# Attention scores in four column strips instead of one product over the whole TensorE array

**Trace summary.** The page is one execution under the profiler, slowest core; times in us unless marked ns, Lnnn a source line. Parts: engine busy times, 40 slices in busy tenths (PEclk is TensorE's granted clock), DMA queues, the critical chain, the costliest instruction groups (busy, mean ns, idle before and its releaser), DMA issues.

```text
span 387.1 us, 8962 instructions
## 1 busy us (share of the span) xinstructions
PE 356.9 (92%) x2308; PEld 158.7 (41%) x2346; DVE 250.6 (65%) x699; ACT 301.9 (78%) x524; POOL 190.5 (49%) x291
## 2 busy tenths in 40 slices
PE   5788999998499999999999999999999999998796
PEld 5456423222034545454444545444444543421133
DVE  7997765781058833886268833886268834786386
ACT  1556788897278888888788888888888888899481
POOL 8436206777834344544454344543454342777720
PEclk9989999999799999999999999999999999999899
DMA  6665997251233424424244434424243202233201
GB/s 161 130 196 156 290 331 242 79 178 54 64 99 107 116 75 92 141 72 124 65 121 108 111 80 109 118 72 129 64 120 108 76 16 65 77 98 102 54 22 54
DMA packets 47480, 43.34 MB, mean 112 GB/s; under 512 B 5861, under 2 KB 41253, under 8 KB 47309
## 3 DMA queue, kind: packets, MB, share of 16 engines
q1 hardware_dynamic: 44493, 38.16, 35.2%
q0 software_dynamic: 2048, 4.20, 3.6%
q10 hardware_dynamic: 912, 0.66, 0.8%
HBM read 31.09 MB, written 12.10 MB: 112 GB/s over the span
## 4 chain that ended last, share of the span: by engine, by line
PE 66%; POOL 15%; DVE 9%; issue 6%; ACT 3%; POOLq 0%; ACTq 0%; DVEq 0%
PE ps L1308 25%; PE ps L1397 23%; PE ps L1340 9%; POOL xslot_dram L636 8%; POOL xn_cols L684 6%; PE ps L1354 4%; ACT probs L778 3%; DVE xn L846 2%; PE ps L1329 1%; DVE probs L903 1%; POOL v_aug L612 1%; PE ps L1212 1%; DVE st L824 1%; DVE ps L957 1%; PE ps L1206 1%
## 5 line engine op out<-in xcount | busy, mean ns | idle before, releaser
L778 ACT ACTIVATE probs<-ps 128x512 f32<-128x512 f32 x384 | 204.9, 604 | 33.4 <-DVE ps L957 24.9
L1397 PE MATMUL ps<-q_aug,k_aug 128*128 128x512 bf16 x475 | 145.8, 386 | 7.1 <-ACT probs L778 2.4
L1308 PE MATMUL ps<-probs,v_aug 128*32 128x512 f32 x1024 | 138.6, 614 | 11.2 <-POOL v_aug L612 10.5
L957 DVE SCALAR_TENSOR_TENSOR ps<-ps,ndelta,toep 128x256 f32<-128x256 f32 (+2 forms) x160 | 74.6, 513 | 46.7 <-PE ps L1397 45.7
L1397 PEld LDWEIGHTS ps<-q_aug,k_aug 128*128 128x128 bf16 x512 | 40.9, 98 | 132.7 <-ACT probs L778 90.8
L782 ACT ACTIVATE probs<-ps 128x1024 f32<-128x1024 f32 x64 | 64.2, 1023 | 25.0 <-PE ps L1397 24.2
L957 DVE SCALAR_TENSOR_TENSOR ps<-ps,toep 128x384 f32<-128x384 f32 (+2 forms) x160 | 65.5, 451 | 26.7 <-PE ps L1397 26.1
L650 POOL TENSOR_TENSOR room<-room,gv_sb 128x256 f32<-128x256 f32 x39 | 28.7, 736 | 58.2 <-ACT room L786 57.7
L612 POOL TENSOR_TENSOR v_aug<-v_all,bv_sb 128x32 f32<-128x32 f32 (+1 forms) x64 | 15.1, 260 | 63.4 <-PE ps L1308 61.3
L1308 PEld LDWEIGHTS ps<-probs,v_aug 128*32 128x32 f32 x1024 | 20.5, 108 | 61.3 <-issue 57.7
L636 POOL DMA_INDIRECT xslot_dram<-xn,slot x32 | 31.3, 977 | 27.9 <-DVE slot L1017 18.8
(11 more groups left out here) (139 smaller groups left out, 240.4 us busy)
## 6 DMA issues: line engine op xcount, KB each, us to landing
w_ring<-in_w_t SPq DMA_DIRECT2D x39, 256.0 KB, 2.8
q_aug<-parts_dram SPq DMA_DIRECT2D x144, 32.0 KB
k_aug<-parts_dram SPq DMA_DIRECT2D x48, 96.0 KB
toep<-ext_dram SPq DMA_DIRECT2D x4, 768.0 KB, 7.9
parts_dram<-room SPq DMA_DIRECT2D x8, 384.0 KB, 3.1
yslot_dram<-ytok SPq DMA_DIRECT2D x43, 64.0 KB, 1.7
xslot_dram<-hid SPq DMA_DIRECT2D x1, 2496.0 KB, 11.1
room<-xslot_dram SPq DMA_DIRECT2D x39, 64.0 KB, 2.1
```

The source lines that it names most:

```text
L778: act.activation(p[:, j2 * CHUNK:(j2 + 1) * CHUNK], ps[:, 2 * (h % 2) + j2, :], ACT.Exp, scale=QSCALE).then_inc(probs_ready, 1)
L957: last = dve.scalar_tensor_tensor(s, s, less, table, ALU.add, ALU.add)
L1308: last = mm(ps[32 * h:32 * h + VROW, PV_BANKS[c], :], v_aug[:, j, h, :], probs[:, (g % 2) * HG + h, j2 * CHUNK:(j2 + 1) * CHUNK], start=(j ...
L1397: mm(ps[:, 2 * (h % 2) + j2, :], k_aug[:, h, j * P:(j + 1) * P], q_aug[:, h, c * CHUNK:(c + 1) * CHUNK], start=True, stop=True).then_inc(s ...
```

**Starting point.**

| what | before |
|---|---|
| time, median of 3 | 388.28 us |
| span of the profiled execution | 387.1 us |
| TensorE matmul busy | 356.9 us (92%) |
| ScalarE busy | 301.9 us (78%) |
| VectorE busy | 250.6 us (65%) |
| GpSimd busy | 190.5 us (49%) |
| TensorE busy from 120 to 300 us | 44.69 to 44.74 us of each 45, granted clock 1.00 |
| TensorE busy from 80 to 120 us | 32.73 us of 40, granted clock 0.91 |
| TensorE busy from 345 to 370 us | 20.21 us of 25, granted clock 0.93 |
| chain from 329 to 360 us | GpSimd's gathers (L684), 0.95 us each |
| weight loads of one `attend` half | 0.16 us from 206.60, all eight |

**Reference program.**

```python
# x: (2, 1024, 128), 16 heads of 8 dimensions
xn = layernorm(x)
q, k, v = split(xn @ W_qkv + b_qkv)
scores = einsum('bihd,bjhd->bhij', q, k) / sqrt(8) + rel_bias[clip(i - j + 128, 0, 256)]
attn = softmax(scores)
att = einsum('bhij,bjhd->bihd', attn, v) @ W_out + b_out
# 8 experts, the best two of each token, DFF 256
g, u = xn @ W1[e] + b1[e], xn @ W2[e] + b2[e]
moe = sum over the two e of weight[e] * ((silu(g) * u) @ W3[e] + b3[e])
out = x + att + moe
```

**Patch.** Each bank of scores is made by four products, each with 32 keys as its weights, all with the same 512 columns of q, into the 32 partitions of the bank that belong to those keys. The semaphore is raised by the last of the four. Nothing else differs; a step with 8 products of scores has 32.

```diff
                         j = 2 * jp + j2
-                        mm(ps[:, 2 * (h % 2) + j2, :], k_aug[:, h, j * P:(j + 1) * P], q_aug[:, h, c * CHUNK:(c + 1) * CHUNK],
-                           start=True, stop=True).then_inc(scores_ready, 1)
+                        for strip in range(0, P, 32):
+                            last = mm(ps[strip:strip + 32, 2 * (h % 2) + j2, :], k_aug[:, h, j * P + strip:j * P + strip + 32],
+                                      q_aug[:, h, c * CHUNK:(c + 1) * CHUNK], start=True, stop=True, tile_position=(0, strip))
+                        last.then_inc(scores_ready, 1)
```

**Estimate beforehand.** TensorE was taken to bound the kernel from 120 to 328 us. Stagger of 0.08 and exposed loads of 0.16 us a step made 39 x 0.24 = 9.4 us, slower: 397.5 us; predicted 397 us, range 387 to 409.

**Outcome.** Slower: a run takes 1.9% more time than it did.

The kernel with the change takes 395.13 us (median of 4, 394.09 to 395.94) against 387.97 us (387.13 to 388.86) before, a ratio of 1.0186, 95% interval 1.0158 to 1.0214: slower by 7.2 us.

A forecast was written before the change was run, and what follows sets the result against it.

The forecast's parts named there:

- Strips run side by side: Scores in each expert-tile step: a wave of four bf16 strips should take about 0.22 us, a whole bank 0.216 us.
- 0.01 us a wave of four strips for staggered starts: Scores, 8 banks a step: staggered starts of the four strips add 0.01 us a wave, 0.08 us a step.
- Four switches a step, moved and not saved: Switches between whole array and strips go from around `attend` to around the expert's products, still four; 0.25 us moved.
- The fp32 load exposed on two places: Expert's first fp32 product behind a drain: its 0.191 us weight load, hidden before, costs 0.08 us each, 0.16 a step.
- The sum: All 39 steps with an expert tile: 0.24 us each, 9.4 us slower, giving 397.5 us.
- The other side: Drains at four switches 0.03 us cheaper each, fp32 load hidden: 4.7 us saved, 383.6 us; faster by over 0.3%: 0.17.

**Why the prediction was right, and which terms were off.**

Forecast were 397 us (387 to 409) and a slowdown; measured were 395.13 us against 387.97, ratio 1.0186 (1.0158 to 1.0214).

**Main cause.** TensorE bounds the kernel while the expert tiles run (it is busy 179.94 of the 180 us from 120 to 300 us), and each of the 39 steps with an expert tile switches four times between whole array and column strips. The change didn't alter that number; it moved the switches from around `attend`, the fp32 products of the probabilities and v, to around the expert's products. There strips are left towards an fp32 product, whose 128-column weight load then has nothing to hide under: 0.11 us, twice a step. Less 0.04 to 0.05 us saved each time on the switches themselves, a step takes 5.57 instead of 5.44 us. Shown by this: with only the bank directly ahead of the expert's products made whole again, and six of eight still in strips, the kernel took 386.96 us; with strips only in the four banks ahead of the expert's products it took 395.08 us; only in the four behind them, 387.54 us. Behind strips the first fp32 product's load starts with the product instead of 0.21 us ahead of it, and the longest product rose from 276 to 377 ns.

**Strips run side by side: right.** Four strips of 32 keys were to take 0.22 us, as one whole product. Two banks take 0.43 to 0.44 us in either form.

**0.01 us a wave of four strips for staggered starts: wrong, it is nought.** The step held 0.08 us for it, 3.1 us in all. Strips that follow strips gave no such cost: the scores ahead of `attend` take 0.44 us and `attend` itself 0.86, the streams alone.

**Four switches a step, moved and not saved: right in number, slightly off in size.** The prediction put 0.25 us on the pair of switches around `attend`; from start to start it cost 0.23 us (0.09 in, 0.14 out), and 0.02 us of the 0.14 stays when `attend` is entered from the whole array but followed by strips. It also took the 0.54 us of the chain of waits for the scores ahead of `attend`, where that chain has it on those behind; the sum doesn't depend on this. Between other neighbours a switch costs 0.09 to 0.10 us in and 0.09 to 0.11 out. The Trainium skill, page TensorEngine Tiling (Array Packing), section Key Properties, says that changing the tiling mode, and not merely the tile, drains TensorE. The traces agree that each change has a price: making just the one bank ahead of the expert's products in strips doubled the switches, lengthened the step to 6.06 us and the kernel to 413.07 us.

**The fp32 load exposed on two places: right, and the main term, but sized too low.** It was put at 0.08 us each. Measured were 0.11: the last expert products took 0.82 us behind strips and 0.71 behind a whole bf16 bank, both followed by strips. A second size: a short bf16 product put ahead of the fp32 ones in the kernel before, so that the load could no longer run under the scores, lengthened that piece by 0.11 us too, and not by the product's own 0.053. The Trainium skill, page TensorE: Matmul & The Clock Gate, section LDWEIGHTS (loading the stationary operand), gives a load as columns / 1.2 ns, by which 128 columns are an estimated 107 ns; the 0.11 us agree with that for fp32, though the load's record lasts 191 ns. The Trainium skill, the same page, section Weight-path perf modes — Fast Weight Load (FWL) and DoubleRow, says that the fast weight load (FWL) applies to 128 weights that aren't fp32; the trace is in line with it and doesn't single it out, as a whole bf16 bank behind strips costs 0.11 us in all, drain included, and the fp32 products 0.20 to 0.21.

**The sum.** Forecast 0.24 us a step and 9.4 us (from 388.28 us that makes 397.7, not 397.5). Measured 0.13 us a step, 39 x 0.13 = 5.1 us. The 0.08 us a step for stagger isn't there and the switches came out 0.09 us a step cheaper than those they replaced, while the loads cost 0.06 us a step more than was put on them: 0.24 - 0.08 - 0.09 + 0.06 = 0.13. That the time lay so near the forecast is in part these errors cancelling. Three steps longer by 0.22 us add 0.7 us; about 1.4 us of the 7.2 has no term here, and its cause is open. It doesn't lie between the last `expert_in` and VectorE's last addition, 68.0 us before and 68.1 with the change in the profiled executions.

**The other side.** The strongest way to a faster kernel was switches cheaper by 0.03 us each together with a hidden load, 4.7 us in all. Of the first about two thirds are there, 0.09 us a step instead of 0.12. The load isn't hidden behind strips; where a whole bf16 bank hides it again, a step takes 5.39 us and the kernel comes out at a ratio of 0.9979 (0.9961 to 0.9997), not at a gain of 4.7 us.

**What to carry to other kernels.**

Count the switches between whole array and strips, not the products in strips: here a bank in strips took as long as a whole one, and a switch cost about 0.1 us. What stands first behind a switch matters too; where the modes must alternate, leave strips towards a product whose own weight load costs little and whose stream is long, here a bf16 bank of 512 columns, so that an fp32 load hides under it. And before a form of product is changed to suit one neighbour, look at the neighbour on its other side: that is where the switch goes.

**What the runs showed of the hardware that was not expected.**

- A short bf16 product ahead of an fp32 one doesn't cost its stream of 0.053 us: it cost 0.11 us where it separated the fp32 load from the long product that had covered it, and 0.02 us where the load was bare already.
- `attend` entered from the whole array takes 0.88 us, behind strips 0.86. Its first load, of 32 columns, starts with its first product in the one case and 0.21 us ahead of it in the other. So the 0.02 us may be the same bare load as the expert's 0.11 us, with a quarter of the columns; no run tests it.
- With heads 1 and 3 in strips, the step at each of the three jumps back in TensorE's loop is longer: 5.79 to 5.80 us instead of 5.57 with the full change, 5.68 to 5.71 instead of 5.39 with heads 1 and 3 alone or with all but the bank ahead of the expert in strips, 5.86 to 5.93 instead of 5.61 with the added product. With those heads whole it isn't (5.44 before, 5.62, 5.66 and 6.06 in the others, the jumps included), though strips in heads 0 and 2 alone make as many instructions as strips in heads 1 and 3 alone. With the full change most of it lies between the start of the `attend` ahead of the jump and that of the scores behind it, 1.04 to 1.06 us instead of 0.86. What it is was not tried.
